# Routing products six tiles behind the output projection, and the bias of the projection as one product of two rows

### What is the reference?

```python
N, D, H, E, TOP_K, FS, MOE_FF = 2048, 512, 16, 16, 2, 1408, 256
hidden = concat_over_heads(softmax(masked(leaky_relu(scores))) @ seq)   # N x D
x = x + elu(hidden @ W_out + b_out)
xn = layernorm(x)
logits = xn @ gate_w.T                          # N x E, two experts chosen per row
shared = (silu(xn @ w_gate.T) * (xn @ w_up.T)) @ w_down.T * sigmoid(xn @ shared_gate_w.T)
out = x + shared + sum over the two chosen experts of share * expert(xn)
```

### What was edited?

The routing product of a tile comes six tiles behind its projection in place of four, so six stay for the feed-forward, two in each of its first three steps. What VectorE does with the logits starts one step later (`first_logits` at step 3, `count_tiles` at 9, `lay_out_slots` at 10 beside `shares`); `rows` and `mark` stay in the first steps of block 1. The bias's high part sits in row 0 and its low part in row 32 of one operand, and the row of ones has a one at both, so one product in place of two adds the bias to a tile.

```diff
--- before.py
+++ after.py
@@ -27,7 +27,7 @@
 
 HIGH_EVEN_AT, COPY_LATER_AT, COPY_FIRST_AT, HIGH_AT = 1, 2, 4, 6
 OPERAND_AT, FOLD_LATER_AT, LOW_EVEN_AT, FOLD_FIRST_AT, COUNTS_AT, LOW_AT = 1, 4, 5, 7, 8, 11
-ROUTE_LAG = 4
+ROUTE_LAG = 6
 HIGH_LAG = 2
 SPLIT_AFTER = [3, 5, 7, 9]
 LOW_SPLIT_AFTER = [7, 10]
@@ -50,10 +50,9 @@
 EXTRA_BLOCK = 6
 FEW = PER_BLOCK * (EXTRA_BLOCK - FIRST_BLOCK)
 MARKS = 8
-LATE_ROUTES = [0, 0, 1, 1]
-BEST_AT, RANKS_AT, EXPS_AT, COUNT_AT = 2, 6, 6, 8
-SHARES_AT = 10
-MARK_FROM = 2
+LATE_ROUTES = [0, 0, 1, 1, 2, 2]
+BEST_AT, RANKS_AT, EXPS_AT, COUNT_AT, SHARES_AT, ROWS_AT = 3, 7, 7, 9, 10, FC
+MARK_FROM = ROWS_AT + 2
 MARK_TO = MARK_FROM - (-2 * T // MARKS)
 
 SUM_TILES = {
@@ -234,7 +233,8 @@
                 pattern=[[-P, KC], [DH, H]], channel_multiplier=-1)
             last.then_inc(diag_ready, 1)
         pool_step.settle(pool, pool.memset(keep["pass_row"][:], 0.0))
-        pool_step.settle(pool, pool.memset(keep["pass_row"][0:1, :], 1.0))
+        for row in (0, DH):
+            pool_step.settle(pool, pool.memset(keep["pass_row"][row:row + 1, :], 1.0))
 
         pool.wait_ge(x_in[2], 16)
         for j in range(T):
@@ -642,7 +642,7 @@
             act.wait_ge(w_in, 16)
             act.activation(keep["wo"][:, 0], keep["w_out_raw"][:], ACT.Copy, scale=WS).then_inc(out_high, 1)
             act.wait_ge(b_in, 16)
-            act.activation(keep["bias"][:, 0, :], keep["b_raw"][:], ACT.Copy, scale=WS).then_inc(out_high, 1)
+            act.activation(keep["bias"][:], keep["b_raw"][:], ACT.Copy, scale=WS).then_inc(out_high, 1)
             act.wait_ge(r_in, 16)
             act.activation(keep["wr"][0][:], keep["wr_raw"][:], ACT.Copy, scale=WS).then_inc(out_high, 1)
 
@@ -794,7 +794,7 @@
                     m += 1
                 if h == 1 and j == LOW_AT + 1:
                     split_out(0, keep["wo"][:, 1], keep["w_out_raw"][:], keep["wo"][:, 0])
-                    split_out(1, keep["bias"][:, 1, :], keep["b_raw"][:], keep["bias"][:, 0, :])
+                    split_out(1, keep["bias"][DH:2 * DH, :], keep["b_raw"][DH:2 * DH, :], keep["bias"][DH:2 * DH, :])
                     split_out(2, keep["wr"][1][:], keep["wr_raw"][:], keep["wr"][0][:])
                 if j == OPERAND_AT and h + 1 < H:
                     operand(h + 1)
@@ -981,9 +981,7 @@
                 for a, b in ((0, 0), (0, 1), (1, 0)):
                     pe.matmul(p_y[q][:], heads_t[:, c, t, a, :], wo[:, b, c, :], start=(n == 0), stop=False)
                     n += 1
-            for b in range(2):
-                mm = pe.matmul(p_y[q][:], pass_row[:], bias[:, b, :], start=False, stop=(b == 1))
-            mm.then_inc(projected, 1)
+            pe.matmul(p_y[q][:], pass_row[:], bias[:], start=False, stop=True).then_inc(projected, 1)
 
         pe.wait_ge(out_low, 3)
         for group in range(H // PER_GROUP):
@@ -1496,10 +1494,10 @@
                         for n, f in enumerate(LATE_ROUTES):
                             if f == now[1]:
                                 route(pe, T - ROUTE_LAG + n)
-                    if isinstance(i, int) and now == ("D", RANKS_AT) and i == 0:
+                    if isinstance(i, int) and now[0] == "D" and i * FC + now[1] == RANKS_AT:
                         ranks()
-                    if isinstance(i, int) and now[0] == "D" and i == 1 and MARK_FROM <= now[1] < MARK_TO:
-                        use_marks(now[1])
+                    if isinstance(i, int) and now[0] == "D" and MARK_FROM <= i * FC + now[1] < MARK_TO:
+                        use_marks(i * FC + now[1])
             if isinstance(i, int) and i == FIRST_BLOCK - 1:
                 turn(0, 0, 0)
         all_blocks(pe, body)
@@ -1556,7 +1554,7 @@
                        .then_inc(silu_ready, 1)
                     if zero and 4 <= f + 2 < FC:
                         split_shared(f + 2)
-                    if zero and f == EXPS_AT:
+                    if isinstance(i, int) and i * FC + f == EXPS_AT:
                         act.wait_ge(exps_in, 1)
                         act.activation(ratio[:], ratio[:], ACT.Exp).then_inc(exps_out, 1)
                         act.wait_ge(logits_ready, 1)
@@ -1712,7 +1710,6 @@
 
         def body(i, used=SLOTS):
             zero = isinstance(i, int) and i == 0
-            one = isinstance(i, int) and i == 1
             final = isinstance(i, int) and i == BLOCKS - 1
             for k, r, now in places(i):
                 s, pair = slot(i, k)
@@ -1729,23 +1726,24 @@
                     hidden_layer(i, f)
                     if zero and f + 2 < FC:
                         split_shared(f + 2)
-                    if zero and f == BEST_AT:
+                    u = i * FC + f if isinstance(i, int) else T * FC
+                    if u == BEST_AT:
                         first_logits()
-                    if zero and f in (BEST_AT, BEST_AT + 2):
-                        best((f - BEST_AT) // 2)
-                    if zero and f in (BEST_AT + 1, BEST_AT + 3):
-                        lowest((f - BEST_AT) // 2)
-                    if zero and f == COUNT_AT:
+                    if u in (BEST_AT, BEST_AT + 2):
+                        best((u - BEST_AT) // 2)
+                    if u in (BEST_AT + 1, BEST_AT + 3):
+                        lowest((u - BEST_AT) // 2)
+                    if u == COUNT_AT:
                         count_tiles()
-                    if zero and f == COUNT_AT + 1:
+                    if u == COUNT_AT + 1:
                         lay_out_slots()
-                    if zero and f == SHARES_AT:
+                    if u == SHARES_AT:
                         shares()
-                    if one and f < 2:
-                        rows(f)
-                    if one and MARK_FROM <= f < MARK_TO:
-                        mark(f)
-                    if one and f == MARK_TO:
+                    if u in (ROWS_AT, ROWS_AT + 1):
+                        rows(u - ROWS_AT)
+                    if MARK_FROM <= u < MARK_TO:
+                        mark(u)
+                    if u == MARK_TO:
                         dve.wait_ge(mark_used, MARK_TO - MARK_FROM)
                         dve.tensor_copy(tokens[:], token_table).then_inc(tokens_ready, 1)
                     for t in SUM_TILES[used].get((i, f), ()) if isinstance(i, int) else ():
@@ -1809,7 +1807,7 @@
                 fsb, _, _ = make_tools(nc, first)
                 keep["w_seq_parts"] = [fsb(f"w_seq_part{r}", [P, KC, 2 * H + D], F16) for r in range(2)]
             keep["wo"] = esb("wo", [P, 2, KC, D], F16)
-            keep["bias"] = esb("bias", [P, 2, D], F16)
+            keep["bias"] = esb("bias", [P, D], F16)
         w_all = sb("w_shared_parts", [P, FC, 2, 3, D], F16)
         keep["w_sh"] = [w_all[:, :, r] for r in range(2)]
```

### Where does the old version spend its time?

How to read it: one execution, slowest core, us unless ns; L and a number is a source line. 1 busy time by engine, 2 the same in 40 slices (tenths; PEclk the granted TensorE clock), 3 DMA queues, 4 the chain that set the end, 5 groups by cost and what they waited for, 6 DMA issues and landing times.

```text
span 1123.8 us, 31417 instructions
## 1 busy us (share of the span) xinstructions
PE 1052.2 (94%) x13144; PEld 815.8 (73%) x13144; DVE 848.4 (75%) x1455; ACT 710.0 (63%) x768; POOL 139.7 (12%) x179
## 2 busy tenths in 40 slices
PE   4899989999999999988799999999999999998997
PEld 4656989999999999943476756666666655655775
DVE  5649899999999999866888666676666666664564
ACT  3646999999999999746441056566565656653000
POOL 4000000000000000010100112222121222221730
PEclk9999999999999999999999999999999999998999
DMA  9950113131141132068653057776776767767751
GB/s 251 107 145 2 41 39 115 41 78 40 40 112 43 41 77 63 18 130 245 151 197 113 20 170 224 225 244 208 242 228 221 226 222 224 228 219 239 227 175 38
DMA packets 97870, 159.29 MB, mean 142 GB/s; under 512 B 38720, under 2 KB 38720, under 8 KB 95680
## 3 DMA queue, kind: packets, MB, share of 16 engines
q1 hardware_dynamic: 89520, 133.88, 37.6%
q0 software_dynamic: 8224, 23.60, 10.3%
HBM read 140.55 MB, written 21.10 MB: 144 GB/s over the span
## 4 chain that ended last, share of the span: by engine, by line
PE 61%; DVE 16%; ACT 12%; issue 7%; DMA 3%; SPq 1%; DVEq 0%; ACTq 0%
PE p_gate_up L1397 19%; PE p_expert_gate_up L1397 9%; PE p_down L1421 8%; ACT over L657 7%; PE acc_later L864 5%; PE p_expert_down L1397 5%; PE acc_later L867 3%; DVE own L767 3%; DVE pick L787 3%; PE p_b L263 2%; PE p_y L982 2%; DVE pick L792 2%; PE acc_first L864 2%; PE p_w L300 1%; PE p_x_turned L1431 1%
## 5 line engine op out<-in xcount | busy, mean ns | idle before, releaser
L657 ACT ACTIVATE over<-a_row,neg_b 128x2048 int8<-128x2048 f32 x172 | 332.2, 1997 | 0.0
L1397 PE MATMUL p_gate_up<-x_parts,w_shared_parts 128*128 128x256 f16 (+1 forms) x2112 | 248.8, 275 | 1.5 <-issue 1.3
L864 PE MATMUL acc_later<-g,pick 128*128 128x132 f16 x2560 | 236.0, 221 | 3.4 <-DVE pick L787 3.4
L864 PEld LDWEIGHTS acc_later<-g,pick 128*128 128x128 fp8e4 x2560 | 233.5, 99 | 3.6 <-DVE pick L787 3.6
L1397 PEld LDWEIGHTS p_gate_up<-x_parts,w_shared_parts 128*128 128x128 f16 x2112 | 207.0, 99 | 39.5 <-issue 1.6
L867 PE MATMUL acc_later<-g,mask 128*128 128x66 f16 x2560 | 235.6, 197 | 0.0
L867 PEld LDWEIGHTS acc_later<-g,mask 128*128 128x128 fp8e4 x2560 | 233.1, 98 | 0.0
L1555 ACT ACTIVATE silu<-p_gate_up 128x256 f32<-128x256 f32 x88 | 33.8, 384 | 182.7 <-PE p_gate_up L1397 182.7
L864 PE MATMUL acc_first<-g,pick 128*128 128x132 f16 x1536 | 144.0, 221 | 3.6 <-DVE pick L787 3.4
L864 PEld LDWEIGHTS acc_first<-g,pick 128*128 128x128 fp8e4 x1536 | 139.3, 98 | 6.0 <-DVE pick L787 5.1
L867 PE MATMUL acc_first<-g,mask 128*128 128x66 f16 x1536 | 143.1, 196 | 0.0
(11 more groups left out here) (200 smaller groups left out, 1355.2 us busy)
## 6 DMA issues: line engine op xcount, KB each, us to landing
w_raw<-in_w_gate_up SPq DMA_DIRECT2D x43, 1024.0 KB, 5.9
w_raw<-in_w_down SPq DMA_DIRECT2D x42, 512.0 KB, 4.6
a_row<-a_rows SPq DMA_DIRECT2D x16, 1024.0 KB, 4.8
y_rows<-y_out SPq DMA_DIRECT2D x40, 256.0 KB, 5.9
w_raw<-in_w_shared SPq DMA_DIRECT2D x11, 768.0 KB, 5.1
x<-in_x SPq DMA_DIRECT2D x8, 1024.0 KB, 7.7
mask<-in_adj_t POOLq DMA_DIRECT2D x16, 256.0 KB, 21.0
xn_rows<-rows SPq DMA_DIRECT2D x16, 256.0 KB, 2.6
```

Of the source, the lines that this page charges most:

```text
L657: act.activation(over[o % OVER][:], a_row[h % 2][:], ACT.Sign, scale=-1.0, bias=keep["neg_b"][:, h * T + j:h * T + j + 1]).then_inc(over_r ...
L864: of_pick = pe.matmul(out, pick[j % RING][:, t * P:(t + 1) * P].bitcast(F8), operands[:, j, 0:2 * GW], start=(j == 0 and r == 0), stop=Fal ...
L1397: mm = pe.matmul(out_ap, lhs(a, c), rhs(b, c), start=(n == 0), stop=(n == 3 * count - 1))
```

### How fast was the old version?

| | before |
|---|---|
| time, median of 3 runs (lowest to highest) | 1127.97 us (1125.9 to 1129.47) |
| profiled execution: its own time / its span | 1125.56 / 1123.8 us |
| TensorE (PE) busy | 1052.2 us, 94% |
| VectorE (DVE) busy | 848.4 us, 75% |
| ScalarE (ACT) busy | 710.0 us, 63% |
| mean granted TensorE clock | 0.988 |
| chain that ended last | PE 61%, DVE 16%, ACT 12%, issue 7%, DMA 3% |

### Did it help?

The kernel now needs 1.0% less time.

| | before | after |
|---|---|---|
| time, median | 1127.32 us (4 runs, 1125.9 to 1129.47) | 1116.07 us (4 runs, 1114.53 to 1116.6) |
| profiled execution: its own time / its span | 1125.56 / 1123.8 us | 1116.57 / 1114.8 us |
| mean granted TensorE clock | 0.988 | 0.988 |

The ratio is 0.9896, with a 95% interval of 0.9876 to 0.9916: about 11 us faster in the timed runs, 9.0 us between the two profiled ones.

A forecast was written before the change was run, and what follows sets the result against it. TensorE's projection was taken as held by row tiles that DMA lands late, with VectorE setting the pace once most waits go. 7.5 us there plus 4.5 us before the third gate-and-up made 12 us less: 1116 us, between 1108 and 1123.

The forecast's parts named there:

- its two gains: 7.5 us off the projection and 4.5 us off the time from its end to the third gate-and-up; sum 12 us.
- the main step: In the projection, most TensorE waits for row tiles (14.9 us in all) go with two more tiles of lag; 7.5 us.
- its limit: Projection: VectorE's ELU sums set the pace, last at 539.4 against a projection end of 550.2 us; at most 12 us.
- rightly put off the path: Projection: the bias product saved, half of 0.59 us per tile, is then off the path.
- the forecast's bound: Projection: from the sum of tile 2 at 494.47 us, 13 tiles at 3.2 us and two 1.67 us splits give 539.4 us.
- The step that missed: Projection's end to third gate-and-up: 15.5 us holds about 8 us of work; last rows and VectorE's tail count, 4.5 us off.
- The logits a step later: VectorE's logits work in the feed-forward's steps: counted as nothing, since it shifts between steps of VectorE.
- The way in which the time might have ended slower: Feed-forward: late rows under three steps, 2.4 us more per low-clock gate-and-up, slots holding a down product; 1132 us, slower 0.04.
- the second gain: 4.5 us off the stretch from the projection's end to the third gate-and-up of the feed-forward.

### Why was the prediction right, and where two of its steps missed?

The forecast was 1116 us (1108 to 1123) and the measured time 1116.07 us. Of its two gains one came in full, the other did not, and a gain that it did not have made up for that. So the main step was right, and that the sum met the measured time to 0.1 us was luck; the two profiled executions stand only 9.0 us apart, and where the other 2 us of the timed gain lie is open.

**Main cause: row tiles no longer hold the projection.** In the kernel before, a routing product waited for a DMA to land its row tile, and as TensorE runs in order the next projection waited behind it. With six tiles of lag these waits fell from 14.9 to 4.5 us between 480 and 640 us of the span, and the projection from 66.64 to 58.89 us. The forecast put all 14.9 us into the projection; 10.2 us of them stood there and 4.7 us in the first steps of the feed-forward, and in the projection 1.7 us were left after the change. With the lag and the later logits alone, and two bias products as before, the projection took 58.70 us and the kernel 1118.72 us, 0.9926 of the time before (0.9914 to 0.9939). By that ratio the lag, with the later logits, gives about 8 of the 11 us.

**The size of that gain was right, its limit only in part.** The forecast let VectorE set the pace, put the most to be had at 12 us, and counted 7.5 of them because loads of x and of the shared weights crowd the queues; 7.75 came. The two times that it set against each other, 539.4 us for VectorE's ELU sum of the last tile and 550.2 us for the end of the projection, are 10.8 us apart; against that sum's own time before, 551.89 us, the bound is 12.5. What took the rest was indeed the loads of the shared weights, but hardly by making rows late (1.7 us). ScalarE, in order too, waited 8.3 us for loads of the shared weights, 5.5 us of it in one wait, with the ELU of the next tile behind it, and TensorE waited 6.3 us for ScalarE to free a PSUM bank. With three of ScalarE's splits of these weights moved two tiles later the waits were gone, the projection took 52.18 us and the kernel 1106.95 us. Then VectorE did set the pace (busy 45.1 of the 46 us from 495 to 541 us), and from tile 2 to tile 15 its ELU sums took 44.8 us; the forecast's bound had 44.9 (494.47 to 539.4 us). In the kernel before, the same edit left the projection at 66.54 us: the second hold sets the time only when the first is gone.

**The bias product was rightly put off the path in the projection, at this lag.** One product or two, the projection is 58.89 or 58.70 us long. At a lag of four it does count: there the one product alone made the projection 2.70 us shorter.

**The step that missed: 4.5 us in the first steps of the feed-forward.** The forecast took 4.5 us off the time between the projection and the third gate-and-up. From the end of the one to the start of the other lay 15.5 us before (550.21 to 565.75 us) and 15.9 us after (543.28 to 559.14 us). The reason is that TensorE finished sooner than the rows did. Timeline of VectorE of the kernel before, 549:572 us, its ELU sum of tile 15:

```profile
551.89 0.69 DVE L1042 SCALAR_TENSOR_TENSOR above<-below,above 128x512 f32<-128x512 f32 x1
```

Timeline of VectorE of the changed kernel, 546:565 us, the same sum:

```profile
547.84 0.69 DVE L1040 SCALAR_TENSOR_TENSOR above<-below,above 128x512 f32<-128x512 f32 x1
```

Before, that sum came 1.7 us after TensorE's last bias product (550.21 us), after the change 4.6 us after it (543.28 us). In the changed kernel the sums of tiles 11 to 15 stand 3.1 us apart with no wait between them, so VectorE had nothing to give there. The last row tiles and the first hidden part come out of the same queue of VectorE, so the first three steps waited in the changed kernel (1.71 us of it at the first down product, for the hidden part that VectorE makes for it), and the clock fell with the idle time: the third gate-and-up took 4.50 us and the first down product 2.74 us, where the kernel before had 2.78 and 1.45 us for them. Those two, 3.0 us, are the larger part of why the stretch from the first down product to the first expert tile grew by 2.36 us.

**What the forecast did not have: 3.5 us in the last blocks.** The stretch from the first expert tile to the end took 472.83 us before and 469.32 us after. On entering the code of the last blocks TensorE halts on issue (idle time for which the profile shows nothing that it waited for) for 2.1 to 2.7 us in all eight traces, and in seven of them it halts a second time further on. In the kernel before that came after 17 products of the first gate-and-up, in the changed one 16 products later, and the code ahead of it is 16 products and 16 weight loads shorter. With 16 small products added near the start of the program, the halt was again after 17 products and the stretch took 473.10 us. The two halts and the products at the low clock account for the difference: with the products between and behind the halts at a granted clock of 0.59 (1023.5 to 1031.8 us) they cost 6.7 us before, 4.0 of it halts; after, at 1.00 (1017.7 to 1026.7 us), only the halts were left, 3.1 us. So in these traces the one bias product saves here not by its work but by moving all later code.

The time of the whole does not settle it: with the 16 products the kernel took 1116.41 us, 0.9913 of the time before (0.9899 to 0.9926), as its projection came 1.2 us sooner and the stretches up to the expert tile were 2.0 us shorter, for reasons left open.

The Trainium skill, "Runtime: NRT & Kernel Launch", section "Instruction fetch mechanics", says that code is fetched ahead in order in blocks of 16 KiB, and that a taken branch to code outside the window waits for a fetch. The first halt, at the entry of a conditional part, agrees with it (2.67 us before, 2.28 after). The same section of the Trainium skill has the crossing of a block as mostly hidden; so soon behind a branch the traces show 0.8 to 2.7 us for the second halt, and 16 KiB is also what one packet of an instruction queue carries on average (1.57 MB in 96 in the kernel before). That the second halt is such a crossing is inferred from its fixed place in the code; the fetch itself was not seen.

**The logits a step later cost nothing, as forecast.** Alone, that made 0.9991 of the time before (0.9981 to 1.0001); it may have given about a microsecond, as TensorE's waits for a hidden part fell from 2.2 to 0.8 us.

The way in which the time might have ended slower, late rows under three steps of the feed-forward at the low clock, did come to pass in part: two gate-and-up products and a down product ran wholly or in part at the low clock, some 4.7 us more than at the full one, where the kernel before lost 2.4 us on one gate-and-up. It cost the second gain, not the first.

### What carries over to other kernels?

When a wait that holds an in-order engine is taken away, look for the next engine in the ring that blocks on something foreign to the tile: here ScalarE's wait for a weight load, 3.4 us before and 8.3 us after, was worth another 8 to 9 us for one changed line. Here a stage's gain on one engine was handed to the next stage only as far as the slowest engine's tail moved too. And where two variants differ in a stretch that neither touches, compare the position of the halts on issue in the code before giving the difference to the edit's work.

### What did the hardware show that was not expected?

Moving TensorE's later code back by 32 instructions took 470 us of unchanged work from 469.32 to 473.10 us. Over all eight traces that stretch took 469.32 to 469.86 us in the three with one bias product and the code unmoved, and 471.27 to 473.10 us in the other five, so 1.4 to 3.8 us more. In those five the second halt stands at the same place and is 0.8 to 2.7 us long: its place is fixed by the code, its length is not. In the two at 471.27 and 471.35 us it was 0.8 and 1.2 us long and the products behind it ran at a granted clock of 1.00; in the other three it was 0.54 to 0.55.
